# K's part copies one position later, zero writes in eight pieces, router logits by tokens, prologue and last router in another order

### What does this kernel compute?

```python
mod = (silu(c) @ wmod).reshape(16, 6, 1, 256)          # sa, ca, ga, sb, cb, gb
ga, gb = sign(ga) * max(|ga|, 0.25), sign(gb) * max(|gb|, 0.25)
h = layernorm(x) * (1 + ca) + sa
q, k, v = split(h @ qkv_w.T + qkv_b); q, k = rope(q), rope(k)
x = x + ga * (softmax(q @ k.T * 0.25) @ v @ proj_w.T + proj_b)
h = layernorm(x) * (1 + cb) + sb
scores = sigmoid(h @ gate_kernel) + gate_bias           # 16 experts in 4 groups
# the 2 best groups by the sum of their 2 best scores, in them the 4 best experts,
# weights normalised and times 2.5
y = sum_e combine[:, e] * ((silu(h @ w_gate[e]) * (h @ w_up[e])) @ w_down[e])
shared = (silu(h @ sw_gate) * (h @ sw_up)) @ sw_down
x = x + gb * (y + shared)
```

### What does the change do?

K's two sets of part copies, their remainders and their DRAM writes move to later positions; for sequence 0 K's parts have a tile of their own, in the room of rows. The eight 1.5 MB writes of zeros into hs, issued in one go at the start of iteration 1, are issued at positions 1, 4, 12 and 15 of iterations 1 and 2, with a semaphore for each half. The router's logits are computed with the tokens' tile as the stationary operand and the 16 expert columns moving, straight into token layout, in place of a product in expert layout, a copy and four transposes. In the prologue three memsets come behind SiLU, and rope, K's and Q's products and the copies no longer wait for the rows of the modulation table. In iteration 16 the router's steps, the scatters and the ranks lie in other positions, and from iteration 16 on the routed results leave PSUM on ScalarE.

```diff
...
+ZERO_AT = (1, 4, 12, 15)
 def router_slots(b):
-    return (4, 5, 8, 9, 11, 11, 12, 13) if b < NB else (3, 4, 4, 5, 7, 7, 8, 9)
+    return (4, 8, 9, 9, 11, 11, 12, 13) if b < NB else (3, 4, 5, 6, 8, 8, 9, 10)
...
 def on_vector(b, e):
-    return e in EXP_GROUPS or b >= NB
+    return e in EXP_GROUPS and b < NB
...
+        first_k = rows[:, :, :].rearrange("p t c -> p (t c)").bitcast(BF16)[:, 0:6 * N] \
+            .rearrange("p (a r n) -> p a r n", a=3, r=2)
+        def parts_of(n, t):
+            return first_k if n == 0 and t else parts[:, :, :, :]
...
-        s_zero = sem("s_zero")
+        s_zero = [sem(f"s_zero{i}") for i in range(2)]
...
-                    sp.dma_start(dst, parts[:, :, r, :]).then_inc(s_prow[t], 16)
+                    sp.dma_start(dst, parts_of(n, t)[:, :, r, :]).then_inc(s_prow[t], 16)
...
-            def write_zeros():
+            def write_zeros(half, j):
-                for i in range(ZERO_DMAS):
-                    half, j = divmod(i, ZERO_DMAS // 2)
-                    dst = hs[half].rearrange("(j t p) c -> j p t c", p=P, t=n)[j]
-                    sp.dma_start(dst, zeros.unsqueeze(1).broadcast_to([P, n, C])).then_inc(s_zero, 16)
+                dst = hs[half].rearrange("(j t p) c -> j p t c", p=P, t=n)[j]
+                sp.dma_start(dst, zeros.unsqueeze(1).broadcast_to([P, n, C])).then_inc(s_zero[half], 16)
...
-                        if b == 1:
-                            write_zeros()
...
+                    if b in (1, 2) and e in ZERO_AT:
+                        write_zeros(b - 1, ZERO_AT.index(e))
...
-                    if more and e == V_SLOT + 2:
+                    if more and e == V_SLOT + 4:
...
-            sp.wait_ge(s_pre, PRE_STEPS)
-            sp.dma_start(modrows, mrow[:, 0:4, :]).then_inc(s_mrd, 16)
-            sp.wait_ge(s_mrd, 16)
+            sp.wait_ge(s_pre, PRE_STEPS)
+            sp.dma_start(modrows, mrow[:, 0:4, :]).then_inc(s_mrd, 16)
+            sp.wait_ge(s_mrd, 16)
...
-                    dst = rope_a[t][r] if which == 0 else parts[:, 2, r, :]
-                    pool.tensor_tensor(dst, rope_a[t][r], parts[:, which, r, :], ALU.subtract).then_inc(s_pp, 1)
+                    dst = rope_a[t][r] if which == 0 else parts_of(n, t)[:, 2, r, :]
+                    pool.tensor_tensor(dst, rope_a[t][r], parts_of(n, t)[:, which, r, :], ALU.subtract).then_inc(s_pp, 1)
...
-                    pool.wait_ge(s_zero, 16 * ZERO_DMAS)
+                    pool.wait_ge(s_zero[p % 2], 16 * ZERO_DMAS // 2)
...
-                        scatters = {8: range(GATHERS)}
+                        scatters = {9: range(GATHERS)}
...
+                    if more and e == V_SLOT + 2:
+                        remainders(b + 1, 1, 0)
+                    if more and e == V_SLOT + 3:
+                        remainders(b + 1, 1, 1)
...
-                    if more and e == V_SLOT + 1:
-                        remainders(b + 1, 1, 0)
-                        remainders(b + 1, 1, 1)
...
-                    act.wait_ge(s_zero, 16 * ZERO_DMAS)
+                    for i in range(2):
+                        act.wait_ge(s_zero[i], 16 * ZERO_DMAS // 2)
...
-                    if t or n:
+                    if n:
-                    act.activation(parts[:, which, r, :], rope_a[t][r], ACT.Copy).then_inc(s_pa, 1)
+                    if n == 1 and t == 0:
+                        act.wait_ge(s_prow[0], 32)
+                    act.activation(parts_of(n, t)[:, which, r, :], rope_a[t][r], ACT.Copy).then_inc(s_pa, 1)
...
-            def logits_copy(n):
-                act.wait_ge(s_lg, 2 * n + 1)
-                act.copy(nrm[0:E, :], T[0:E, :]).then_inc(s_la, 1)
             def router_tanh(n):
-                act.wait_ge(s_lg, 2 * n + 2)
+                act.wait_ge(s_lg, n + 1)
...
-                    logits_at, logits_back = router_slots(b)[0:2]
+                    logits_at = router_slots(b)[0]
-                    if 1 <= b <= NB and e == logits_at:
-                        logits_copy(b - 1)
...
-                    if e == V_SLOT + 1 and more:
+                    if e == V_SLOT + 2 and more:
-                    if e == V_SLOT + 2 and more:
-                        part_copies(b + 1, 1, 1)
...
-                    if 1 <= b <= NB and e == logits_back:
+                    if e == V_SLOT + 2 and more:
+                        part_copies(b + 1, 1, 1)
+                    if 1 <= b <= NB and e == logits_at:
-            act.wait_ge(s_pre, PRE_STEPS)
+            act.wait_ge(s_pre, TABLE_STEPS)
...
+                    pe.wait_ge(s_pre, PRE_STEPS)
...
-                for c in range(CT):
-                    mm = pe.matmul(T[0:E, :], gk_s[:, c, :], hf[:, c, :], start=(c == 0), stop=(c == CT - 1))
+                for t in range(TT):
+                    for c in range(CT):
+                        mm = pe.matmul(T[:, t * E:(t + 1) * E], hf[:, c, t * P:(t + 1) * P], gk_s[:, c, :],
+                                       start=(c == 0), stop=(c == CT - 1))
-                turned["logits"] = 2 * n + 1
-            def logit_transposes(n):
-                turn_bank_free()
-                for t in range(TT):
-                    mm = pe.transpose(T[:, t * E:(t + 1) * E], nrm[0:E, t * P:(t + 1) * P], ident[0:E, 0:E])
-                mm.then_inc(s_lg, 1)
-                turned["logits"] = 2 * n + 2
+                turned["logits"] = n + 1
             def iteration(b):
-                logits_at, logits_back, _, _, rank_at = router_slots(b)[0:5]
+                logits_at, _, _, _, rank_at = router_slots(b)[0:5]
...
-                    if 1 <= b <= NB and e == logits_back:
-                        logit_transposes(b - 1)
...
-            pe.wait_ge(s_pre, PRE_STEPS)
+            pe.wait_ge(s_pre, TABLE_STEPS)
...
-                    dve.wait_ge(s_zero, 16 * ZERO_DMAS)
+                    for i in range(2):
+                        dve.wait_ge(s_zero[i], 16 * ZERO_DMAS // 2)
...
-                        dve.wait_ge(s_lg, 2 * b)
...
-                        dve.wait_ge(s_lg, 2 * (n - 1))
...
-                dve.wait_ge(s_la, 2 * b + 2)
+                dve.wait_ge(s_la, b + 1)
...
             def iteration(b):
-                _, _, router_a, router_b, _, idx_at, te_at, wk_at = router_slots(b)
+                _, router_a, router_b, router_c, _, idx_at, te_at, wk_at = router_slots(b)
...
+                    if 1 <= b <= NB and e == router_c:
...
             def second_rows(b):
+                if b == 0:
+                    dve.wait_ge(s_prow[1], 32)
...
-            step(dve.memset(ks[ROWS:ROWS + SHIFT_ROWS, :, :], 1.0))
-            step(dve.memset(v_s[:, :, :, 0:H * VW], 1.0))
-            step(dve.memset(v_s[:, :, :, H * VW:], 0.0))
+            step(dve.memset(ks[ROWS:ROWS + SHIFT_ROWS, :, :], 1.0))
+            step(dve.memset(v_s[:, :, :, 0:H * VW], 1.0))
+            step(dve.memset(v_s[:, :, :, H * VW:], 0.0))
...
+            assert pre[0] == TABLE_STEPS, pre[0]
+            rope(0, 0)
+            rope(0, 1)
...
-            rope(0, 0)
-            rope(0, 1)
-SILU_STEPS = 6
-PRE_STEPS = SILU_STEPS + 6 + 7 + 5 + 1 + 9
+SILU_STEPS = 3
+TABLE_STEPS = SILU_STEPS + 3 + 6 + 7 + 5 + 1
+PRE_STEPS = TABLE_STEPS + 9
```

### What does the profiler show before the change?

How to read it: one execution, slowest core, us unless ns; L and a number is a source line. 1 busy time by engine, 2 the same in 40 slices (tenths; PEclk the granted TensorE clock), 3 DMA queues, 4 the chain that set the end, 5 groups by cost and what they waited for, 6 DMA issues and landing times.

```text
span 2334.5 us, 34270 instructions
## 1 busy us (share of the span) xinstructions
PE 2011.0 (86%) x10096; PEld 1124.8 (48%) x10112; DVE 1607.1 (69%) x3215; ACT 1352.5 (58%) x2417; POOL 1085.1 (46%) x964
## 2 busy tenths in 40 slices
PE   5586888899999989999999999899999999897980
PEld 3122333445554555545455555555454555455660
DVE  5545576757778686868787787868786886646542
ACT  0464656577676666666767667566667666541110
POOL 1010204420254646372836466373737375837576
PEclk8597979799999999999999999999999999998995
DMA  2748324344263727263645537272636455435554
GB/s 93 159 112 250 73 44 109 88 118 107 86 202 97 184 76 204 92 171 95 172 156 140 144 102 218 85 180 70 178 118 168 111 136 174 118 102 161 177 167 95
DMA packets 229406, 311.23 MB, mean 133 GB/s; under 512 B 28513, under 2 KB 205025, under 8 KB 222321
## 3 DMA queue, kind: packets, MB, share of 16 engines
q1 hardware_dynamic: 143728, 183.18, 29.6%
q0 software_dynamic: 33280, 75.53, 12.2%
q10 hardware_dynamic: 52224, 50.34, 6.6%
HBM read 169.95 MB, written 138.48 MB: 132 GB/s over the span
## 4 chain that ended last, share of the span: by engine, by line
PE 62%; DVE 15%; ACT 6%; issue 5%; DMA 5%; SPq 4%; POOL 2%; ACTq 0%; POOLq 0%; DVEq 0%
PE GU L983 15%; PE S L1142 10%; PE S L1130 9%; PE Y L1039 7%; PE S L1106 6%; ACT pt L828 3%; DMA hin<-hs 3%; PE T L1006 3%; DVE mx L1371 3%; DVE pt L1386 3%; PE S L983 2%; SPq L479 2%; PE I L1022 2%; PE S L1197 2%; PE S L951 1%
## 5 line engine op out<-in xcount | busy, mean ns | idle before, releaser
L841 ACT ACTIVATE pt<-S 128x512 f32<-128x512 f32 x1024 | 548.0, 602 | 87.0 <-PE S L1130 75.6
L828 ACT ACTIVATE pt<-S 128x1024 bf16<-128x1024 f32 x384 | 385.4, 1029 | 93.5 <-PE S L1106 82.9
L1106 PE MATMUL S<-ks,qs 96*128 96x512 bf16 x1024 | 319.7, 414 | 97.1 <-ACT pt L828 44.9
L1130 PE MATMUL S<-qs,ks 98*128 98x512 bf16 x1024 | 323.3, 390 | 39.4 <-ACT pt L841 24.8
L983 PE MATMUL GU<-w_s,hT 128*128 x1376 | 332.9, 385 | 11.9 <-ACT hT L795 7.9
L652 POOL DMA_INDIRECT hs<-rows,idx x256 | 256.0, 1000 | 143.6 <-issue 74.5
L1386 DVE TENSOR_TENSOR pt<-pt 128x2048 bf16<-128x2048 bf16 (+3 forms) x384 | 305.4, 795 | 9.3
L983 PEld LDWEIGHTS GU<-w_s,hT 128*128 128x128 f32 x1376 | 258.5, 193 | 57.2 <-issue 22.5
L1142 PE MATMUL S<-pt,v_s 128*32 128x512 f32 x2048 | 282.1, 622 | 0.0
L627 POOL TENSOR_TENSOR rstd<-ve,mhalf 128x4 f32<-128x4 f32 x32 | 33.4, 1043 | 527.6 <-DVE ve L1443 527.4
L1039 PE MATMUL Y<-w_s,inT 128*128 (+1 forms) x1024 | 266.3, 388 | 9.2 <-ACT inT L802 6.0
(11 more groups left out here) (190 smaller groups left out, 3201.0 us busy)
## 6 DMA issues: line engine op xcount, KB each, us to landing
hin<-hs SPq DMA_DIRECT2D x192, 256.0 KB
ys<-yst ACTq DMA_DIRECT2D x192, 256.0 KB
part_rows<-parts SPq DMA_DIRECT2D x64, 384.0 KB, 2.6
qs<-part_rows SPq DMA_DIRECT2D x192, 128.0 KB
ks<-part_rows SPq DMA_DIRECT2D x192, 128.0 KB
hs<-yst SPq DMA_DIRECT2D x8, 1536.0 KB, 13.4
xl<-x SPq DMA_DIRECT2D x16, 512.0 KB, 5.6
xa<-x SPq DMA_DIRECT2D x16, 512.0 KB, 3.9
```

The source lines that it names most:

```text
L828: act.activation(tiles_b[e % 2][:, 2 * j:2 * j + 2, :], S4[:, lo:lo + 2, :], ACT.Copy).then_inc(s_ra, 1)
L841: act.activation(pt[:, g % 2, j, :], S[s % 3], ACT.Exp, scale=SM_SCALE).then_inc(s_ex, 1)
L1106: mm = pe.matmul(banks[j], qs[0:ROWS, h, q * P:(q + 1) * P], ks[0:ROWS, h, :], start=True, stop=True)
L1130: pe.matmul(S[s % 3], ks[0:ROWS + SHIFT_ROWS, h, kt * P:(kt + 1) * P], qs[0:ROWS + SHIFT_ROWS, h, :], start=True, stop=True).then_inc(s_st, 1)
```

### How fast was the old version?

| what | value |
|---|---|
| median of 3 runs | 2324.27 us (2320.48 to 2339.28) |
| profiled execution: own time / span | 2336.45 us / 2334.5 us |
| busy, share of the span | PE 86%, PEld 48%, DVE 69%, ACT 58%, POOL 46% |
| chain that ended last, by engine | PE 62%, DVE 15%, ACT 6%, issue 5%, DMA 5%, SPq 4%, POOL 2% |
| mean granted TensorE clock | 0.939 of full speed |

### What happened to the run time?

About level: a run takes 0.44% less time than it did.

| | before | after |
|---|---|---|
| median, 20 runs each | 2325.78 us | 2316.2 us |
| lowest to highest | 2312.99 to 2343.95 us | 2308.7 to 2322.24 us |
| ratio after / before | | 0.9956 (95% interval 0.9936 to 0.9975) |
| profiled execution, own time / span | 2336.45 / 2334.5 us | 2322.24 / 2320.4 us |
| busy: PE, DVE, ACT, POOL | 86%, 69%, 58%, 46% | 87%, 68%, 59%, 47% |

The change makes the kernel faster by 10 us, 0.4%. The forecast was 26 us less than the 2324.27 us of before, 2298 us.

The account below looks back on a forecast made before the run. The prediction took TensorE to bound the overlap of attention and routed steps, VectorE the hand-over between sequences. Its terms -9, -12, -5, +8 and -8 us sum to -26 us, 2298 us, with 2272 to 2326 us as the range.

Parts of the forecast that it names:

- Prologue: At the kernel's start, the 6.90 us memset of ks and K's 2.57 us wait go off the path: -9 us.
- Zeros: The burst of zeros holds back xl's load while VectorE stands still 12.2 us; in pieces the load gets past: -12 us.
- K a position later: ScalarE's 23.3 us of waits for the DRAM write of Q's parts end; a fifth is counted: -5 us.
- The way to the slower side: K's remainders behind GpSimd's gathers delay VectorE's second norm and stacking DMAs; TensorE loses 3 us in 14 iterations: +42 us, 2340 us.
- Logits: Router logits: 16 narrow passes with 190 ns weight loads, 3.0 us against 2.3 us on TensorE: +8 us over 16 sequences.
- Last router: Routed results wait behind the router on VectorE, 19.7 us without routed step; results on ScalarE and router spread out: -8 us.

### Why was the prediction wrong?

Measured is a gain of 10 us, 0.9956 of the time before (0.9936 to 0.9975), where 26 us were forecast. The main cause is that moving K's copies and subtractions later, counted as a gain of 5 us, costs some 14 us: with them put back alone the kernel took 2302.89 us, 0.9895 of the time before (0.9861 to 0.9929) instead of 0.9956, and 0.0061 of 2325.8 us is 14 us. By an estimate from the two intervals the cost lies between 5 and 23 us. Positions below are timed from one tanh of ScalarE to the next.

- **Prologue, predicted -9 us.** Right in mechanism and nearly in size: the residual add that ends iteration 0 comes 7.0 us earlier, and 8.5 to 9.9 us earlier in the traces of four kernels that keep this part of the change. The first products of the prologue begin 3.1 us earlier, K's parts are ready 9.3 us earlier.
- **Zeros, predicted -12 us.** Right: iteration 1 is 12.1 us shorter, and VectorE's wait for xl is gone. With the old logits put back and the zeros in pieces iteration 1 took 109.1 us against 121.5, so it is not the logits. No run put the zeros back alone.
- **K a position later, predicted -5 us.** The step that failed most. It took ScalarE's 23.3 us of waiting as the whole account and looked for the danger in semaphores and in the DMA queue. The waits did end, and in iterations 3 and 4, where GpSimd gathers nothing, position 8 became 3.8 and 1.8 us shorter. From iteration 5 on, in the odd iterations, two of GpSimd's subtractions run straight behind a weighing product, just while VectorE does the router's small steps. The step on 16 elements for each partition grew from 1.51 to 3.86 us in iteration 9 and the router chain from 5.8 to 10.3 us. TensorE stood 3.06 us for the gated product behind it, then its granted clock fell to 0.51, and position 10 went from 10.8 to 14.2 us in odd iterations. Over iterations 5 to 15 TensorE's idle time is 100.9 us before the change, 112.7 after and 101.0 with K put back. With the third part's subtraction cut to 8 of 512 columns and every wait, copy and DMA left in place, position 10 took 10.6 us and the kernel 2286.21 us. So it is mainly the subtractions' run time beside VectorE's steps, not an order or a wait. The Trainium skill, "SBUF — State Buffer", section "Who interferes with whom", says that VectorE and GpSimd share a port pair, that VectorE's 2-port modes contend for it, as its instructions with two SBUF inputs do with a GpSimd instruction that reads SBUF, and that the loser blocks fully. The 3.86 us that end with GpSimd's work agree with the full block. Which of the two cases this step is, no run here shows.
- **The way to the slower side.** It named GpSimd rightly, by another mechanism: the norms behind the softmax waiting for K's subtractions behind the gathers. They never did: in iteration 9 the subtractions ended 8.9 us before that norm, which waited for TensorE, and in the whole run's list of waits no norm waits for them.
- **Logits, predicted +8 us.** Wrong in sign. The term multiplied 16 weight loads by their listed mean of 190 ns and took four wide passes at their listed mean of 595 ns. The trace after lists 192 ns for a load again, yet 16 passes take 1.86 us, 116 ns each, so the listed loads overlap. The four wide passes took 1.9 us and not 2.3, as the row of the trace before has 3.8 us busy for eight. The sum was off as well: 0.7 us over 16 sequences is 11 us and not 8. Gone besides are the transposes, 0.4 us for a sequence, and a 0.57 us copy on ScalarE, which TensorE waited for at that place. With the old logits alone put back the ratio rose from 0.9956 to 1.0022, 15 us. For the load itself the Trainium skill, "TensorE: Matmul & The Clock Gate", section "LDWEIGHTS (loading the stationary operand)", has columns / 1.2 ns, 107 ns by that rule as an estimate; the 116 ns of a pass lie near it.
- **Last router, predicted -8 us.** Wrong in sign: the stretch from the residual add of iteration 15 to the end, the tail, is 4.7 us longer. Reading 19.7 us without a routed step, the prediction did not follow the chain on to the scatters. One position later, the last of them lands at 2151.5 us, and TensorE stands 3.81 us for tokens and then runs at a granted clock of 0.51 for 6 us. With the router's positions and scatters put back, and results still leaving PSUM on ScalarE, the tail took 259.4 us instead of 267.6, and 262.9 before the change. That moving the results to ScalarE brings the 3.5 us between 262.9 and 259.4 is likely, but was not tried alone; the logits do not, as with the old ones the tail took 267.0 us.

The parts come to -15 us: -7 for the prologue, -12 for the zeros, -15 for the logits, +14 for K and +5 for the tail. The two profiled executions differ by -14.1 us, the medians by -10. The 5 us that stay open are less than the uncertainty of K's or the logits' part alone, so the sum is no proof of any one of them. K's term missed by 19 us and the logits' by 23, in opposite directions, so it is luck that the total was off by no more than 16 us.

### What carries over to other kernels?

A wait that a move ends is only half of the account: list what the moved work will run beside, on the engine that shares a resource with it, above all short steps in a serial chain that the busiest engine waits behind. Work put later in a chain of router, scatter and load must be followed to its last consumer. Price many narrow matmuls from the time of a whole row of them, not from the listed length of one weight load. Compare single executions by the idle time of the busiest engine: two executions of the same stretch differed by 8.6 us in length and by 0.1 us in TensorE's idle time.

### What did the runs show of the hardware?

- VectorE's step on 128x16 f32 takes 0.17 us alone, in iterations 5 to 14 of the traces 1.5 to 1.8 us beside one GpSimd product of 1.05 us, and 3.86 to 3.89 us where two GpSimd subtractions follow that product with no gap: it got no turn between them. In iteration 9 it was already held 0.55 us before the product began, while GpSimd was issuing an indirect DMA.
- Not every VectorE instruction is held: MAX8, MATCH_REPLACE8 and the products with a PSUM operand kept their lengths in the whole run (0.38 to 0.42 us for the gated product in all 234 cases, 0.15 to 0.18 us for MAX8 and MATCH_REPLACE8), while TENSOR_SCALAR and TENSOR_TENSOR with SBUF operands alone were drawn out.
- TensorE's granted clock fell to the level of 1.2 GHz with its stops in positions 10 of iterations 5 to 14, over the six traces: in or just behind all 15 stops of 3.1 us, 8 of 15 stops of 1.75 us, and none of the 30 whose longest stop was 1.1 us or less. One fall made an even position 12.7 us long instead of 11.1.
- Sixteen f32 matmul passes with 16 moving columns and a new weight tile each take 1.86 us, as long as four passes with 512 columns.
